# Depthwise convolution with gated experts: outer transfers spread over three queues, with semaphores of their own

**Trace summary.** How to read it: one execution, slowest core, us unless ns; L and a number is a source line. 1 busy time by engine, 2 the same in 40 slices (tenths; PEclk the granted TensorE clock), 3 DMA queues, 4 the chain that set the end, 5 groups by cost and what they waited for, 6 DMA issues and landing times.

```text
span 1425.6 us, 18109 instructions; the slowest of 8 cores (1399.7 to 1425.6 us)
## 1 busy us (share of the span) xinstructions
PE 1062.7 (75%) x6344; PEld 751.2 (53%) x6344; DVE 1136.2 (80%) x1961; ACT 695.8 (49%) x744; POOL 473.0 (33%) x404
## 2 busy tenths in 40 slices
PE   3566667666567666766769999979999889989156
PEld 1222223223222222232268998979999889978133
DVE  5777667777667786777758888898888988898997
ACT  2554445545445555555555555535555445545015
POOL 5455456646555556565600000000000000000376
PEclk9988888888878988799889999999999999999668
DMA  5988888888888888898869888745655555544528
GB/s 150 313 296 286 266 270 304 306 283 303 259 269 288 296 303 290 283 308 303 282 209 271 236 251 244 255 158 180 211 185 197 185 174 193 177 152 144 203 71 335
DMA packets 96025, 345.36 MB, mean 242 GB/s; under 512 B 15232, under 2 KB 42048, under 8 KB 87744
## 3 DMA queue, kind: packets, MB, share of 16 engines
q1 hardware_dynamic: 79568, 335.24, 69.8%
q10 hardware_dynamic: 16368, 8.97, 3.1%
HBM read 228.56 MB, written 115.61 MB: 241 GB/s over the span
## 4 chain that ended last, share of the span: by engine, by line
DMA 32%; DVE 32%; ACTq 14%; ACT 7%; PE 4%; issue 4%; POOL 3%; POOLq 2%; SPq 0%; DVEq 0%
DMA taps_x_kept_then_mixture<-in_x_last_col 29%; DVE taps_x_kept_then_mixture L763 11%; DVE taps_x_kept_then_mixture L757 7%; ACTq L301 6%; PE psum L464 4%; ACTq L306 4%; ACT n_conv_then_y_then_x_own L564 3%; DVE q_norm L748 3%; DMA n_conv_then_y_then_x_own<-conv_scratch 3%; ACTq L305 2%; DVE stats L734 2%; ACT exps L595 2%; POOLq L154 2%; DVE exp_total_inverse L755 1%; DVE distances L750 1%
## 5 line engine op out<-in xcount | busy, mean ns | idle before, releaser
L432 PE MATMUL psum<-taps_x_kept_then_mixture 128*64 128x392 f32 x2048 | 451.8, 595 | 241.8 <-POOL taps_x_kept_then_mixture L512 214.8
L464 PE MATMUL psum<-xperts_projection_linear,n_conv_then_y_then_x_own 128*128 128x196 f32 x3136 | 552.5, 336 | 47.0 <-ACT n_conv_then_y_then_x_own L581 46.8
L464 PEld LDWEIGHTS psum<-xperts_projection_linear,n_conv_then_y_then_x_own 128*128 128x128 f32 x3136 | 526.7, 193 | 72.6 <-ACT n_conv_then_y_then_x_own L581 67.8
L432 PEld LDWEIGHTS psum<-taps_x_kept_then_mixture 128*64 128x64 f32 x2048 | 188.4, 162 | 465.2 <-ACT n_conv_then_y_then_x_own L564 262.3
L686 DVE BATCH_NORM_STATS2 ept_and_stats_then_x_own<-n_conv_then_y_then_x_own 128x6 f32<-128x392 f32 x512 | 252.3, 555 | 125.9 <-ACT n_conv_then_y_then_x_own L564 125.3
L542 ACT ACTIVATE taps_x_kept_then_mixture<-taps_x_kept_then_mixture 16x1344 f32<-16x1344 f32 x128 | 169.3, 1323 | 348.1 <-DMA taps_x_kept_then_mixture<-in_x_last_col 308.0
L648 DVE COPY taps_x_kept_then_mixture<-taps_x_kept_then_mixture 32x2688 f32<-32x2688 f32 x128 | 224.5, 1755 | 64.2 <-DMA taps_x_kept_then_mixture<-in_x_last_col 61.4
L534 POOL TENSOR_TENSOR ept_and_stats_then_x_own<-ept_and_stats_then_x_own,affine 128x1568 f32<-128x1568 f32 x4 | 38.1, 9554 | 635.8 <-DVE affine L711 623.1
L581 ACT ACTIVATE n_conv_then_y_then_x_own<-n_conv_then_y_then_x_own,affine 128x1024 f32<-128x1024 f32 (+1 forms) x198 | 232.1, 1220 | 12.1 <-DMA n_conv_then_y_then_x_own<-conv_scratch 11.9
L510 POOL COPY taps_x_kept_then_mixture<-taps_x_kept_then_mixture 32x448 f32<-32x448 f32 x128 | 163.1, 1274 | 220.8 <-DMA taps_x_kept_then_mixture<-in_x_last_col 219.5
L512 POOL COPY taps_x_kept_then_mixture<-taps_x_kept_then_mixture 16x1344 f32<-16x1344 f32 x128 | 193.4, 1511 | 7.5
(11 more groups left out here) (108 smaller groups left out, 410.5 us busy)
## 6 DMA issues: line engine op xcount, KB each, us to landing
taps_x_kept_then_mixture<-in_x SPq DMA_DIRECT2D x128, 784.0 KB
conv_scratch<-n_conv_then_y_then_x_own SPq DMA_DIRECT2D x128, 688.0 KB, 5.2
n_conv_then_y_then_x_own<-conv_scratch SPq DMA_DIRECT2D x85, 1024.0 KB, 6.5
out<-taps_x_kept_then_mixture SPq DMA_DIRECT2D x16, 784.0 KB, 4.0
n_conv_then_y_then_x_own<-conv_of_last_columns SPq DMA_DIRECT2D x12, 1024.0 KB, 5.7
conv_of_last_columns<-taps_x_kept_then_mixture SPq DMA_DIRECT2D x11, 768.0 KB, 10.4
ept_and_stats_then_x_own<-in_x_own SPq DMA_DIRECT2D x7, 784.0 KB, 7.3
taps_x_kept_then_mixture<-in_x ACTq DMA_DIRECT2D x248, 18.0 KB
```

What stands on the lines that cost most here:

```text
L432: done = nc.tensor.matmul(psum[p % 2][h * POS:(h + 1) * POS, j * BANK:j * BANK + SUB], taps_at[:, block % 2, 2 * (p % BLOCK_PAIRS) + h, :] ...
L464: done = nc.tensor.matmul(unit_psum(u)[:, t, 0:COLUMNS], y[:, u % CV_SLOTS, g, t * P:(t + 1) * P], weights[:, g, :], start=g == 0, stop=g ...
```

**Starting point.**

- median of 3 runs: 1423.63 us
- the profiled execution: 1427.45 us
- its span, slowest core: 1425.6 us
- spans of the cores: 1399.7 to 1425.6 us
- busy: PE, DVE, ACT, POOL: 75%, 80%, 49%, 33%
- DMA packets: 96025, 345.36 MB

**Computes.**

```python
# N, C, H, W = 32, 256, 56, 56; E = 4, D = 64, COUT = 256; all float32
y = conv_general_dilated(x, dw_w, (1, 1), padding=((1, 1), (1, 1)), feature_group_count=C)   # depthwise 3x3
y = relu(batchnorm(y, bn1_scale, bn1_bias))            # statistics over n, h, w
q = einsum('nchw,dc->ndhw', y, proj_w) + proj_b
dist2 = |q|^2 + |prototypes|^2 - 2 * q . prototypes
weights = softmax(-abs(gamma) * dist2, axis=1)
expert_out = einsum('nchw,eoc->neohw', y, expert_w)
mixed = einsum('neohw,nehw->nohw', expert_out, weights)
out = relu(batchnorm(mixed, bn2_scale, bn2_bias) + x)
```

**Patch.** The corner transfers of a pair (two, 18.0 KB each) are issued by GpSimd (POOL), after its copy of the kept columns; ACT issues the two small ends of the corners, SP the last row and the last column. The last column goes straight to its place in the x slot, 32 elements at a time, where it went to an edge buffer, from which POOL copied it. The x semaphore of a slot becomes three, for patch, outer transfers (halo) and corners. The copies wait for the patch, PE waits for the other two. ACT's copy stands behind the move out of PSUM in its program, where it stood ahead of it. The hunks left out give back the space of the edge buffer.

```diff
--- before.py
+++ after.py
@@ -68,6 +68,7 @@
     WINDOW[CORNER_AT + _i * CORNER_STEP] = (_r + SIDE, _c + SIDE)
 LAST_ROW = slice(BELOW_AT, BELOW_AT + len(TOP), 2)
 LAST_COL = slice(SOURCE.index((0, 0)), SOURCE.index((SIDE - 1, 0)) + 1)
+BESIDE_LAST_COL = slice(BESIDE_AT + LAST_COL.start, BESIDE_AT + LAST_COL.stop)
 CORNER_LAST_ROW = slice(WINDOW.index((SIDE, SIDE + 1)), QUAD, 2 * CORNER_STEP)
 CORNER_LAST_COL = slice(WINDOW.index((SIDE, SIDE)), QUAD, CORNER_STEP)
 LAST_COL_ROWS = [r for r, c in SOURCE[LAST_COL]] + [r for r, c in WINDOW[CORNER_LAST_COL]]
...
@@ -273,10 +271,12 @@
         terms_ready = sem("tap_terms_ready")
         fold_ready, folded, fold_copied = sem("fold_ready"), sem("folded"), sem("fold_copied")
         placed, placed_act, placed_dve = sem("placed"), sem("placed_kept_by_act"), sem("placed_kept_by_dve")
-        x_in = [sem(f"x_loaded{i}") for i in range(X_SLOTS)]
+        patch_in = [sem(f"patch_loaded{i}") for i in range(X_SLOTS)]
+        halo_in = [sem(f"halo_loaded{i}") for i in range(X_SLOTS)]
+        corner_in = [sem(f"corner_loaded{i}") for i in range(X_SLOTS)]
         cleared, cleared_pool, below_copied = sem("outside_cleared"), sem("outside_cleared_by_pool"), sem("below_copied")
         below_copied_pool = sem("below_copied_by_pool")
-        beside_copied, edge_copied = sem("beside_copied"), sem("edge_copied")
+        beside_copied = sem("beside_copied")
         conv_done, conv_kept, conv_measured = sem("conv_done"), sem("conv_kept"), sem("conv_measured")
         conv_out = [sem(f"conv_stored{i}") for i in range(STAGE_SLOTS)]
         aggregated, averages, centred = sem("aggregated"), sem("averages"), sem("centred")
@@ -292,19 +292,34 @@
         out_stored = sem("out_stored")
 
         N_PARAMS = 10
-        X_LOADS = 16 * 7
-
-        def load_halo(queue, p):
-
-            s, across = p % X_SLOTS, len(TOP) // 2
+        HALO_LOADS, CORNER_LOADS = 16 * 4, 16 * 2
+
+        def wait_cleared(engine, p):
+
+            if p < X_SLOTS // 2:
+                engine.wait_ge(cleared, p + 1)
+            elif p < X_SLOTS:
+                engine.wait_ge(cleared_pool, p + 1 - X_SLOTS // 2)
+
+        def load_corner(queue, p):
+
+            s = p % X_SLOTS
             for h in range(2):
                 queue.dma_start(x_rows[CORNER_AT:QUAD:CORNER_STEP, s, h * GRID:(h + 1) * GRID - 1, 0:GRID_ROW - N],
                              x[p, CORNER_FROM:len(TOP), h].rearrange("o (y q) -> o y q", q=GRID_ROW)[:, 1:, N:]
-                             ).then_inc(x_in[s], 16)
-            queue.dma_start(x_ring[CORNER_LAST_ROW, s, :, DOWN:COLS - N], x_last_row[p, across - 2:across, :, N:]).then_inc(x_in[s], 16)
-            queue.dma_start(x_rows[CORNER_LAST_COL, s, :, GRID_ROW - N:], x_last_col[p, SIDE:]).then_inc(x_in[s], 16)
-            queue.dma_start(x_ring[LAST_ROW, s, :, DOWN:], x_last_row[p]).then_inc(x_in[s], 16)
-            queue.dma_start(edge[LAST_COL, s], x_last_col[p, 0:SIDE]).then_inc(x_in[s], 16)
+                             ).then_inc(corner_in[s], 16)
+
+        def load_corner_ends(queue, p):
+
+            s, across = p % X_SLOTS, len(TOP) // 2
+            queue.dma_start(x_ring[CORNER_LAST_ROW, s, :, DOWN:COLS - N], x_last_row[p, across - 2:across, :, N:]).then_inc(halo_in[s], 16)
+            queue.dma_start(x_rows[CORNER_LAST_COL, s, :, GRID_ROW - N:], x_last_col[p, SIDE:]).then_inc(halo_in[s], 16)
+
+        def load_last(queue, p):
+
+            s = p % X_SLOTS
+            queue.dma_start(x_ring[LAST_ROW, s, :, DOWN:], x_last_row[p]).then_inc(halo_in[s], 16)
+            queue.dma_start(x_rows[BESIDE_LAST_COL, s, :, GRID_ROW - N:], x_last_col[p, 0:SIDE]).then_inc(halo_in[s], 16)
 
         block = ctx.enter_context(nc.Block())
 
@@ -312,7 +327,7 @@
         def _(sp):
             def load_patch(p):
 
-                sp.dma_start(x_ring[BASE_AT:BESIDE_AT, p % X_SLOTS], x[p]).then_inc(x_in[p % X_SLOTS], 16)
+                sp.dma_start(x_ring[BASE_AT:BESIDE_AT, p % X_SLOTS], x[p]).then_inc(patch_in[p % X_SLOTS], 16)
 
             sp.dma_start(tap_rows, taps).then_inc(taps_in, 16)
             sp.dma_start(masks[:, :], term_masks).then_inc(taps_in, 16)
@@ -321,11 +336,9 @@
             for p in range(1, X_SLOTS):
                 load_patch(p)
             for p in range(X_SLOTS):
-                if p < X_SLOTS // 2:
-                    sp.wait_ge(cleared, p + 1)
-                else:
-                    sp.wait_ge(cleared_pool, p + 1 - X_SLOTS // 2)
-                load_halo(sp, p)
+                wait_cleared(sp, p)
+                load_corner_ends(sp, p)
+                load_last(sp, p)
             with nc.allow_non_contiguous_dma(reason="small parameters, once"):
                 sp.dma_start(proj_rows[:, :], proj).then_inc(params_in, 16)
                 sp.dma_start(proto_d[:, :], protoT).then_inc(params_in, 16)
@@ -344,6 +357,7 @@
                 if p + X_SLOTS < PAIRS:
                     sp.wait_ge(conv_done, p + 1)
                     load_patch(p + X_SLOTS)
+                    load_last(sp, p + X_SLOTS)
                 sp.wait_ge(conv_kept, p + 1)
                 sp.dma_start(conv[p], stage[:, p % STAGE_SLOTS, 0:SENT]).then_inc(conv_out[p % STAGE_SLOTS], 16)
             for stored in conv_out:
@@ -426,7 +440,8 @@
                 pe.wait_ge(below_copied, p + 1)
                 pe.wait_ge(below_copied_pool, p + 1)
                 pe.wait_ge(beside_copied, p + 1)
-                pe.wait_ge(edge_copied, p + 1)
+                pe.wait_ge(halo_in[s], HALO_LOADS * (p // X_SLOTS + 1))
+                pe.wait_ge(corner_in[s], CORNER_LOADS * (p // X_SLOTS + 1))
                 for j in range(COLS // SUB):
                     for h in range(2):
                         done = nc.tensor.matmul(psum[p % 2][h * POS:(h + 1) * POS, j * BANK:j * BANK + SUB],
@@ -496,35 +511,38 @@
 
             for i in range(X_SLOTS // 2, X_SLOTS):
                 nc.gpsimd.memset(x_ring[0:QUAD, i], 0.0)
-                nc.gpsimd.memset(edge[:, i], 0.0).then_inc(cleared_pool, 1)
+                nc.gpsimd.memset(x_rows[BESIDE_AT:P, i, :, GRID_ROW - N:], 0.0).then_inc(cleared_pool, 1)
+                pool.wait_ge(cleared_pool, i + 1 - X_SLOTS // 2)
             nc.gpsimd.memset(ident[:, :], 0.0).then_inc(ident_cleared, 1)
             pool.wait_ge(ident_cleared, 1)
             nc.gpsimd.affine_select(out=ident[:, :], in_=ident[:, :], compare_op=ALU.not_equal, fill=1.0, base=0,
                                     pattern=[[-1, P]], channel_multiplier=1).then_inc(ident_ready, 1)
 
 
-            def copy_edge(p):
+            def copy_below(p):
                 if p >= AHEAD + 1:
                     pool.wait_ge(kept_copied, p - AHEAD)
-                pool.wait_ge(x_in[p % X_SLOTS], X_LOADS * (p // X_SLOTS + 1))
-                nc.gpsimd.tensor_copy(x_rows[BESIDE_AT:P, p % X_SLOTS, :, GRID_ROW - N:],
-                                      edge[:, p % X_SLOTS]).then_inc(edge_copied, 1)
+                wait_cleared(pool, p)
+                pool.wait_ge(patch_in[p % X_SLOTS], 16 * (p // X_SLOTS + 1))
                 nc.gpsimd.tensor_copy(x_ring[BELOW_AT:BELOW_AT + len(TOP), p % X_SLOTS, 1, 0:DOWN],
                                       x_ring[BASE_AT:BASE_AT + len(TOP), p % X_SLOTS, 1, GRID_ROW:]).then_inc(below_copied_pool, 1)
 
 
+            for p in range(X_SLOTS):
+                wait_cleared(pool, p)
+                load_corner(pool, p)
             pool.wait_ge(ident_ready, 1)
             for p in range(AHEAD):
-                copy_edge(p)
-                pool.wait_ge(edge_copied, p + 1)
+                copy_below(p)
                 pool.wait_ge(below_copied_pool, p + 1)
             for p in range(PAIRS):
                 if p + AHEAD < PAIRS:
-                    copy_edge(p + AHEAD)
-                    pool.wait_ge(edge_copied, p + AHEAD + 1)
+                    copy_below(p + AHEAD)
                     pool.wait_ge(below_copied_pool, p + AHEAD + 1)
                 pool.wait_ge(conv_kept, p + 1)
                 nc.gpsimd.tensor_copy(kept_columns(p)[:, 0], stage[:, p % STAGE_SLOTS, SENT:COLS]).then_inc(kept_copied, 1)
+                if p + X_SLOTS < PAIRS:
+                    load_corner(pool, p + X_SLOTS)
 
 
             pool.wait_ge(norm_ready, 2)
@@ -538,7 +556,8 @@
         def _(act):
 
             def copy_below(p):
-                act.wait_ge(x_in[p % X_SLOTS], X_LOADS * (p // X_SLOTS + 1))
+                wait_cleared(act, p)
+                act.wait_ge(patch_in[p % X_SLOTS], 16 * (p // X_SLOTS + 1))
                 nc.scalar.activation(x_ring[BELOW_AT:BELOW_AT + len(TOP), p % X_SLOTS, 0, 0:DOWN],
                                      x_ring[BASE_AT:BASE_AT + len(TOP), p % X_SLOTS, 0, GRID_ROW:], ACT.Copy
                                      ).then_inc(below_copied, 1)
@@ -551,8 +570,6 @@
                     for part in range(PARTS // 2):
```

(17 more changed lines are left out.)

**Forecast.** The DMA engines were to bound the convolution stage: 4.7 us of transfer plus 0.27 for small packets, 5.0, taken as 5.25 us a pair against 5.5. The gain of 0.27 x 128 = 35 us gave 1388 us, range 1350 to 1424.

**Outcome.** The edit saved 3.4% of the run time.

| | before | after |
|---|---|---|
| median | 1422.75 us (4 runs, 1416.28 to 1424.78) | 1373.82 us (4 runs, 1366.92 to 1377.82) |
| ratio to before, 95% interval | | 0.9659 [0.9604, 0.9713] |
| span of the profiled execution | 1425.6 us | 1375.0 us |
| move out of PSUM, start of the first and the last | 29.7, 717.3 us | 25.0, 668.1 us |
| one pair of channels (their difference / 127) | 5.41 us | 5.06 us |

The account below looks back on a forecast made before the run.

Parts of the forecast that it names:

- The waits break the loop: Convolution stage: copies waiting for the patch alone end ACT's loop through the outer transfers, some 12 us for two pairs.
- The next bound: Convolution stage after the change: the DMA engines bound it, at 5.25 us a pair, a gain of 35 us.
- Its pair before: Convolution stage before the change: about 705 / 128 = 5.5 us a pair, of which 0.86 is 4.7 us of transfer.
- The small packets of the last column: Last column's load in 32-element pieces: about 100 more packets a pair at 0.042 us on 16 engines, 0.27 us.
- the allowance for a queue never quite full: DMA engines: fuller queues lengthen each transfer, so 5.25 us a pair was taken in place of 5.0.
- POOL was taken too light: POOL without the edge copy, with two issues more: about 1.51 + 0.35 + 1.3 = 3.2 us a pair.
- the way to a slower kernel: POOL's issues cost several us each beside DVE's copies; POOL bounds above 5.6 us a pair, 1462 us at 5.8; slower 0.15.

**Why the prediction was right, and where its steps missed.**

It forecast 1388 us (1350 to 1424) and faster; measured were 1373.82 us, ratio 0.9659 [0.9604, 0.9713].

**The main cause.** Before, each pair's six outer transfers were issued by ACT one behind the other, and ACT's copy for two pairs later waited for the last of them to land. This loop, 10.8 us in the mean for two pairs, set the time: from 100 to 620 us the last column's transfer was 61.7% of the chain of waits and ACT's outer issues 28%, while the DMA engines were busy for 0.86 of the time. Two changes together, neither alone, take it away. With separate waits the copies start when the patch is there. With the issues spread over three engines the outer transfers, for which PE now waits, are issued early enough, and ACT doesn't stand behind its own issues. With the issues spread but copies that wait for everything the kernel took 1412.87 us, with separate waits but all six issues on ACT 1437.14 us, and with both 1373.82 us. The pair fell from 5.41 to 5.06 us and the DMA share rose to 0.96.

**"The waits break the loop" was half of it.** The prediction named the loop rightly and listed the issues' move, but laid the gain on the waits and saw no harm in issues on ACT. By its reasoning the kernel with the waits parted and all six issues left on ACT should have gained too. It was slower than before (ratio 1.0138 [1.0086, 1.019]). From 100 to 620 us ACT stood 178.5 us for its own issues, single ones taking up to 3.78 us in place of 0.65 with the DMA engines full. PE stood 126.4 us for the last column (once 8.93 us, for a transfer that landed 15.54 us after its issue) and 65.9 us for ACT's copy, and after such a stop the DMA engines ran dry (share 0.62). That the forecast came near is in part luck: the change held the spread that its reasoning did not ask for. Putting the last row and column on SP brought 1437.14 to 1385.5 us, the corners on POOL 1385.5 to 1373.82 (ratios 0.9798 [0.9732, 0.9864] and 0.9659 [0.9604, 0.9713]), so the corners are the smaller step. It must be the right spread, too: with all six on SP its eight issues a pair took 5.7 us, and the kernel 1469.65. The Trainium skill, DMA: Bandwidth & Descriptors, section Issuing engines are not separate DMA queues, says that issuing from several engines saves only the time on the sequencer, usually small beside the transfer. Here it isn't small: between all six on ACT and the spread of the change lie 63 us. The trace shows time on the sequencer (ACT's 178.5 us) and late landings (PE's 126.4 us) side by side, and no run parts the two.

One step between is missing. In each run with separate waits and all six issues on ACT, ACT's copy also stood behind its move out of PSUM, and PE waited for that copy. The kernel before with nothing but its waits parted was not run, so how much of the loss would be left with the copy ahead is open.

**The next bound was right in kind, its size off.** The prediction took the DMA engines as the next bound, with 5.0 us of transfer and 5.25 us a pair, a gain of 35 us (from its 5.5 us a pair the sum gives 32 to 33). The pair took 5.06 us, the gain is 49 us. Its pair before, 705 / 128 = 5.5 us, holds the start of the stage too; between the moves out of PSUM it was 5.41. Two terms were too high. The small packets of the last column had been put at 0.27 us a pair from a mean over packets of many sizes; with the column loaded in whole rows the pair took 4.99 us, so they cost about 0.07, if anything. And the allowance for a queue never quite full was 0.25 us; measured is 5.06 - 0.96 x 5.06 = 0.2 us. The busy time of the DMA engines itself rose from 0.86 x 5.41 = 4.65 to 0.96 x 5.06 = 4.86 us a pair, of which the small packets explain a third at most; the rest is open. That the bytes bound it now is shown by two runs. With half of the patch bytes left out the kernel took 1250.1 us, 4.07 us a pair, where DVE's 1.98 + 0.26 + 1.73 us are the bound. With a fifth slot it took 1359.1 us, 15 us less where a bound by landing time would have given 64 or more; the patch landed after 18.0 us in place of 13.9. The Trainium skill, SBUF — State Buffer, section A bandwidth-pool intuition that's wrong (but worth ruling out), gives about 358 GB/s for a core's share of HBM and calls HBM the usual bound; the trace has, as means over 200 us, 309 GB/s at a share of 0.96 and 320 with five slots, so it lies near that figure without reaching it. No run here tells HBM from the DMA engines themselves.

**POOL was taken too light.** It was put at 3.2 us a pair; its rows give 2.53 + 0.35 + 2 x 0.60 = 4.1 us. Its copy grew from 1.51 to 2.53 us, because the patch's landing now starts it at the same moment as DVE's copy each time. Before, POOL's copy of the last column out of the edge buffer stood there and took the overlap (1.28 us in the mean, 0.56 at the least), so taking it away saved POOL 0.26 us and not 1.28. POOL isn't the bound, as 4.1 is under 5.06 us, but its longer copy is 9.1% of the chain of waits and ends 105.6 of PE's 171.7 us of waits (100 to 620 us). So the way to a slower kernel that the prediction had named, POOL as the bound above 5.6 us, didn't come about. An issue on POOL took 0.60 us in the mean, no more than one on ACT.

**A part that the prediction left out.** ACT's copy moved behind its move out of PSUM. With that alone put back the kernel took 1363.1 us (ratio 0.9599 [0.9548, 0.965]), no slower than after, so it has no share in the gain. The pair took 4.92 us there at a DMA share of 0.99: in this order the DMA engines were fuller still.

What the direct last column, and with it the end of POOL's edge copy, is worth beside queues that don't block was not settled: the edge copy was put back only together with all six issues on ACT (1451.0 us against 1437.14, with overlapping intervals).

**What to carry to other kernels.**

A wait that is taken away at one engine can come back at another: here PE stood for the landing for which the copies no longer waited. So ask of each transfer who waits for it now, and how early it is issued. Look also at what stands ahead of the issues and behind them in the same engine's program, and put them where nothing urgent follows; then count the issues on that queue, since 0.6 to 0.7 us each add up to a bound of their own at eight a pair. When a loop by latency is broken, take busy share times period as the estimate of the next bound, and check it by leaving bytes out.

**What was not expected of the hardware.**

An issue can block its engine: with all six outer transfers issued by ACT it took 0.65 us as a rule and up to 3.78 us with the DMA share at 1.01. On SP the same happened with five slots (3.03 us for the last row in the chain of waits, 1.87 in the median), where only transfers stand behind it; that kernel took 1359.1 us all the same. What the blocking cost there was not measured.

POOL's copy of 16x1344 took 1294 ns at the least and 2612 in the median after the change, while DVE's copy stayed at 1553 in the median. With all six issues on ACT the two copies were staggered, and POOL's took 1314 in the mean. With ACT's copy ahead of its move both moved to the middle: POOL 1779, DVE 1980. The Trainium skill, SBUF — State Buffer, section Who interferes with whom, says that a DVE copy in a two-port mode and GpSimd exclude each other for a whole instruction, and that issue order decides who waits. The trace agrees as to the exclusion: POOL's copy, starting 0.1 us behind DVE's, takes 2.61 us, close to the 1.45 us left of DVE's copy and its own 1.29 together. That the order decides fits the last pair, but no run here isolates it.

TensorE's granted clock fell after PE had stood still. With all six issues on ACT it was 1.00 from 400 to 405 us, 0.59 in the next 5 us, which had no matmul, and 0.50 in the 5 after that, which is the 1.2 GHz level, though PE was busy for 2.63 of them. Then it was 0.88, and 1.00 again from 420 us on.
